# Threshold search of an expert router: two candidates counted on VectorE and one on ScalarE, over the upper and lower bits as whole floats

## What was changed

The bits are shifted right by 14 and turned into floats (whole numbers), and 8 rounds search the upper 16 bits. Then the weights are rebuilt as (upper - found) * 2^14 + lower, and 7 rounds search the lower 14. The candidates are floats, a half below the whole number. In each round VectorE counts two candidates as before, and ScalarE counts the third: it sums the signs of (limit - value), and TensorE turns that sum into a count with a second matrix of -0.5 and a constant added by one more matmul. The totals are compared, weighted with the unit of the round and summed by one VectorE operation, where there were two, and one addition makes the next candidates. The ScalarE part stands ahead of its weight splits. Constants for the rounds are filled by GpSimd at the start (67 small fills, where there were 90).

```diff
@@ gpsimd, at the start
             for n in range(DIGITS):
-                unit = 1 << (TOP_BIT - 1 - 2 * n)
+                left = (HIGH if n < HIGH else DIGITS) - 1 - n
+                size = float(4 ** left)
+                nc.gpsimd.memset(unit[:, n:n + 1], size)
                 for d in range(3):
-                    nc.gpsimd.memset(digits[:, n, d:d + 1], (d + 1) * unit)
-                    ins = nc.gpsimd.memset(swaps[:, n, d:d + 1], (d + 1) * unit | ((d + 1) * unit >> 2))
-            ins.then_inc(plink_s, 1)
+                    nc.gpsimd.memset(drop[:, n, d:d + 1], (d + 1) * size * 0.75 if left else d + 0.5)
+                    if n in (0, HIGH):
+                        nc.gpsimd.memset(first_cand[:, n // HIGH, d:d + 1], (d + 1) * size - 0.5)
+            nc.gpsimd.memset(rows_all[:, :], float(P * 2 * P // E // 2)).then_inc(plink_s, 1)
@@ scalar
             nc.scalar.activation(ahead[:, :], half_neg[0:1, :], ACT.Silu)
 
+            for n in range(DIGITS):
+                act.wait_ge(val_d, 1 if n < HIGH else 2)
+                if n not in (0, HIGH):
+                    act.wait_ge(cand_d, n)
+                limit = first_cand[:, n // HIGH, 2:3] if n in (0, HIGH) else cand[:, 2:3]
+                with nc.allow_low_precision(reason="whole numbers up to 256 are exact"):
+                    nc.scalar.activation(side[:, :], val[:, :], ACT.Sign, bias=limit, scale=-1.0, accum_out=cnt_a[:, :])\
+                        .then_inc(cnta_d, 1)
+
@@ vector
-            for d in range(3):
-                ins = V.memset(cand[:, d:d + 1], (d + 1) << (TOP_BIT - 1))
-            link(ins)
             dve.wait_ge(r_pe, 1)
-            link(V.tensor_copy(valT[:, :], bank[0][:, 0:2 * P]))
-            for n in range(DIGITS):
-                for d in range(3):
-                    ins = V.tensor_scalar(hit[:, d, :], valT[:, :], cand[:, d:d + 1].bitcast(F32), 0.0, ALU.is_ge,
+            bits = bank[0][:, 0:2 * P].bitcast(I32)
+            link(V.tensor_scalar(valI[:, :], bits, LOW_BITS, None, ALU.arith_shift_right))
+            V.tensor_copy(val[:, :], valI[:, :]).then_inc(val_d, 1)
+            dve.wait_ge(val_d, 1)
+
+            def count_round(n):
+
+                limits = first_cand[:, n // HIGH, :] if n in (0, HIGH) else cand[:, :]
+                for d in range(2):
+                    ins = V.tensor_scalar(hit[:, d, :], val[:, :], limits[:, d:d + 1], 0.0, ALU.is_ge,
                                           ALU.add, accum_out=cnt[:, d:d + 1])
                 ins.then_inc(cnt_d, 1)
-
-                TT(base[:, :], cand[:, :], swaps[:, n, :], ALU.bitwise_xor)
+                V.tensor_tensor(below[:, :], limits, drop[:, n, :], ALU.subtract)
+
+            def settle_round(n, out):
+
                 dve.wait_ge(tot_d, n + 1)
-                V.scalar_tensor_tensor(beats[:, :], bank[1][:, 0:3], float(CAP), digits[:, n, :],
-                                       ALU.is_ge, ALU.mult).then_inc(wonf_d, 1)
-                dve.wait_ge(wonf_d, n + 1)
-                RED(won[:, :], beats[:, :], AX, ALU.max).then_inc(won_d, 1)
+                V.scalar_tensor_tensor(beats[:, :], bank[1][:, 0:3], float(CAP), unit[:, n:n + 1].to_broadcast([P, 3]),
+                                       ALU.is_ge, ALU.mult, accum_out=won[:, :]).then_inc(won_d, 1)
                 dve.wait_ge(won_d, n + 1)
-                TT(cand[:, :], base[:, :], won[:, :].to_broadcast([P, 3]), ALU.bitwise_or).then_inc(cand_d, 1)
+                w = out.shape[1]
+                V.tensor_scalar(out, below[:, 0:w], won[:, 0:1], None, ALU.add).then_inc(cand_d, 1)
                 dve.wait_ge(cand_d, n + 1)
 
-            V.tensor_scalar(thr_sel[:, :], sel_e[:, :], cand[:, 0:1].bitcast(F32), None, ALU.mult).then_inc(r_dve, 1)
+            for n in range(HIGH):
+                count_round(n)
+                if n == 0:
+                    link(V.tensor_scalar(restI[:, :], bits, (1 << LOW_BITS) - 1, None, ALU.bitwise_and))
+                if n == 1:
+                    V.tensor_copy(rest_v[:, :], restI[:, :])
+                settle_round(n, cand[:, :])
+
+            link(V.tensor_scalar(val[:, :], val[:, :], cand[:, 0:1], float(1 << LOW_BITS), ALU.subtract, ALU.mult))
+            V.tensor_tensor(val[:, :], val[:, :], rest_v[:, :], ALU.add).then_inc(val_d, 1)
+            dve.wait_ge(val_d, 2)
+            for n in range(HIGH, DIGITS):
+                count_round(n)
+                if n == HIGH:
+                    link(V.tensor_copy(thr_h[:, :], cand[:, 0:1]))
+                    link(V.tensor_scalar(thr_h[:, :], thr_h[:, :], LOW_BITS, None, ALU.logical_shift_left))
+                settle_round(n, cand[:, :] if n < DIGITS - 1 else thr_l[:, :])
+
+            link(TT(thr_l[:, :], thr_l[:, :], thr_h[:, :], ALU.bitwise_or))
+            V.tensor_scalar(thr_sel[:, :], sel_e[:, :], thr_l[:, 0:1].bitcast(F32), None, ALU.mult).then_inc(r_dve, 1)
@@ tensor
             for n in range(DIGITS):
                 pe.wait_ge(cnt_d, n + 1)
-                MM(bank[1][:, 0:3], same_e[:, :], cnt[:, :], start=True, stop=True).then_inc(tot_d, 1)
+                MM(bank[1][:, 0:2], same_e[:, :], cnt[:, :], start=True, stop=True, skip_group_check=True)
+                MM(bank[1][:, 2:3], ones_b[0:1, :], rows_all[:, :], start=False, stop=False, skip_group_check=True)
+                pe.wait_ge(cnta_d, n + 1)
+                MM(bank[1][:, 2:3], same_n[:, :], cnt_a[:, :], start=False, stop=True, skip_group_check=True)\
+                    .then_inc(tot_d, 1)
```

More of the change, by code:

```diff
@@ L51 @@
 DIGITS = (TOP_BIT + 1) // 2
+HIGH = 8
+LOW_BITS = 2 * (DIGITS - HIGH)
 NV = 2
@@ L187, in build_program @@
         wgt = sb("wgt", [P, NT, E])
[L188 to L192, removed]
+        cand, below = sb("cand", [P, 3]), sb("below", [P, 3])
+        won, beats = sb("won", [P, 1]), sb("beats", [P, 3])
+        unit = sb("unit", [P, DIGITS])
+        drop = sb("drop", [P, DIGITS, 3])
+        first_cand = sb("first_cand", [P, 2, 3])
+        cnt, cnt_a = sb("cnt", [P, 2], BF16), sb("cnt_a", [P, 1], BF16)
+        thr_h, thr_l = sb("thr_h", [P, 1], I32), sb("thr_l", [P, 1], I32)
+        same_n, rows_all = sb("same_n", [P, P], BF16), sb("rows_all", [1, 1], BF16)
         thr_sel, thr_b = sb("thr_sel", [P, E]), sb("thr_b", [P, E])
@@ L253, in build_program @@
         big = [sb(f"big{i}", [P, NT, E]) for i in range(8)]
-        valT = sb("valT", [P, 2 * P])
-        hit = sb("hit", [P, 3, 2 * P], BF16)
+        valI, val = sb("valI", [P, 2 * P], I32), sb("val", [P, 2 * P])
+        restI, rest_v = sb("restI", [P, 2 * P], I32), sb("rest_v", [P, 2 * P])
+        hit = sb("hit", [P, 2, 2 * P], BF16)
+        side = sb("side", [P, 2 * P], BF16)
         reset = sb("reset", [P, 2 * E, NT])
@@ L310, in build_program @@
         r_dve, r_act, r_pe = sem("r_dve"), sem("r_act"), sem("r_pe")
-        cnt_d, tot_d, wonf_d, won_d, cand_d = (sem(n) for n in ("cnt_d", "tot_d", "wonf_d", "won_d", "cand_d"))
+        cnt_d, cnta_d, tot_d, won_d, cand_d, val_d = (sem(n) for n in ("cnt_d", "cnta_d", "tot_d", "won_d", "cand_d", "val_d"))
         pre_d = sem("pre_d")
@@ L756, in mod_rows @@
                     V.tensor_copy(same_e[:, :], same_f)
+                    V.tensor_scalar(same_n[:, :], same_f, -0.5, None, ALU.mult)
                     return
```

## The computation

```python
probs = softmax(xf @ router_w.T)            # 4096 x 8
topw, topi = top_k(probs, 2)
topw = topw / (topw.sum(-1, keepdims=True) + 1e-06)
order = lexsort((-fw, fe))                  # by expert, then by falling weight
keep = rank < capacity                      # capacity = 640, per expert
eo = einsum('ecf,efd->ecd', silu(g) * u, wd)
out = zeros.at[st].add(gathered * (sw * keep)[:, None])
```

## Where the time went without the edit

| what | us |
|---|---|
| time, median of 3 runs (lowest, highest) | 642.36 (642.09, 642.84) |
| the profiled execution: time | 644.53 |
| the profiled execution: span in the trace | 642.6 |
| PE busy in the span | 556.0 (87%) |
| DVE busy in the span | 454.5 (71%) |
| ACT busy in the span | 317.5 (49%) |
| from 224.45 to 256.77, the 15 rounds: length | 32.32 |
| PE, DVE, ACT busy in that stretch | 2.81, 27.59, 1.65 |
| granted TensorE clock in that stretch, share of full speed | 0.50 |

### One profiled run, no edit

The page is one execution under the profiler, slowest core; times in us unless marked ns, Lnnn a source line. Parts: engine busy times, 40 slices in busy tenths (PEclk is TensorE's granted clock), DMA queues, the critical chain, the costliest instruction groups (busy, mean ns, idle before and its releaser), DMA issues.

```text
span 642.6 us, 13343 instructions
## 1 busy us (share of the span) xinstructions
PE 556.0 (87%) x3857; PEld 516.4 (80%) x3857; DVE 454.5 (71%) x1261; ACT 317.5 (49%) x719; POOL 270.6 (42%) x429
## 2 busy tenths in 40 slices
PE   5999889999899400289999999999999999999993
PEld 4677678988777300179999999999999999999993
DVE  4677879998777788877666777668667676666441
ACT  4688768887444500035444544445445444454331
POOL 5788747786678400313017035052070170351321
PEclk9999989999999555579999999999999999999997
DMA  5322268744555640151716627336257066270312
GB/s 170 99 81 66 76 175 260 222 139 133 182 188 188 200 120 1 33 149 51 217 33 124 180 65 156 102 92 151 77 110 204 23 132 173 73 150 2 42 17 24
DMA packets 92470, 75.16 MB, mean 117 GB/s; under 512 B 12156, under 2 KB 89094, under 8 KB 92424
## 3 DMA queue, kind: packets, MB, share of 16 engines
q1 hardware_dynamic: 82344, 57.39, 29.9%
q0 software_dynamic: 8992, 15.90, 13.2%
q10 hardware_dynamic: 1088, 1.31, 0.6%
HBM read 52.41 MB, written 22.16 MB: 116 GB/s over the span
## 4 chain that ended last, share of the span: by engine, by line
PE 60%; DVE 14%; issue 4%; DMA 3%; POOL 2%; ACT 2%; SPq 1%; DVEq 0%; POOLq 0%; ACTq 0%
PE bank L1421 29%; PE bank L1435 13%; PE bank L1456 4%; DVE hit L945 3%; PE bank L1234 2%; PE bank L1333 2%; PE bank L1471 2%; PE bank L1397 1%; DMA mod_all<-mod_store 1%; DVE x L908 1%; DMA w_raw<-wd 1%; PE bank L1313 1%; DVE st L910 1%; PE bank L1378 1%; PE bank L1288 1%
## 5 line engine op out<-in xcount | busy, mean ns | idle before, releaser
L524 POOL DMA_INDIRECT xg<-h_rows,g_idx x40 | 44.1, 1102 | 246.8 <-DVE g_idx L1051 237.1
L1421 PE MATMUL bank<-xT_h,w_h 128*128 128x320 f32 x448 | 140.3, 313 | 1.7 <-DVE xT_l L1080 1.2
L1421 PE MATMUL bank<-xT_l,w_h 128*128 128x320 f32 x448 | 138.6, 309 | 0.0
L1421 PE MATMUL bank<-xT_h,w_l 128*128 128x320 f32 x448 | 138.3, 309 | 0.0
L687 ACT CAST hid_h<-hid 128x320 fp32r<-128x320 f32 x112 | 51.5, 460 | 90.5 <-DVE hid L1108 84.5
L534 POOL DMA_INDIRECT out<-yo,s_idx x40 | 67.1, 1677 | 58.7 <-DVE yo L1173 26.6
L1421 PEld LDWEIGHTS bank<-xT_h,w_h 128*128 128x128 f32 x448 | 84.7, 189 | 3.3 <-issue 2.0
L1421 PEld LDWEIGHTS bank<-xT_l,w_h 128*128 128x128 f32 x448 | 84.6, 189 | 0.0
L1421 PEld LDWEIGHTS bank<-xT_h,w_l 128*128 128x128 f32 x448 | 84.5, 189 | 0.0
L683 ACT ACTIVATE act_g<-bank 128x320 f32<-128x320 f32 x112 | 48.8, 436 | 68.8 <-PE bank L1421 65.8
L1108 DVE TENSOR_TENSOR hid<-act_g,bank 128x320 f32<-128x320 f32 x112 | 54.3, 485 | 38.2 <-ACT act_g L683 36.5
(11 more groups left out here) (201 smaller groups left out, 1277.2 us busy)
## 6 DMA issues: line engine op xcount, KB each, us to landing
w_raw<-wg SPq DMA_DIRECT2D x32, 256.0 KB, 3.7
w_raw<-wu SPq DMA_DIRECT2D x32, 256.0 KB, 4.8
w_raw<-wd SPq DMA_DIRECT2D x16, 512.0 KB, 6.0
x_in<-x SPq DMA_DIRECT2D x32, 128.0 KB, 2.1
q_store<-qT SPq DMA_DIRECT2D x32, 128.0 KB, 2.0
q_in<-q_store SPq DMA_DIRECT2D x32, 128.0 KB, 2.1
x_re<-x SPq DMA_DIRECT2D x32, 128.0 KB, 2.1
out<-x SPq DMA_DIRECT2D x32, 128.0 KB, 2.0
```

Of the source, the lines that this page charges most:

```text
L524: nc.gpsimd.indirect_dma_start(out=xg[par][:, a, :], out_offset=None, in_=h2_rows, in_offset=bass.IndirectOffsetOnAxis(ap=g_idx[par][:, a: ...
L1421: last = MM(bank[2 * h + m][:, 0:HCAP], W[i][:, f, at:at + P], XT[j][:, k, cols], start=n == 0, stop=n == 3 * KC - 1)
```

## Measured

About level: a run takes 0.23% less time than it did.

The ratio of the time after to the time before is 0.9977, with a 95% interval from 0.9967 to 0.9988: 1.5 us less (0.8 to 2.1), from 20 runs each with medians of 643.25 us before and 642.11 us after (the medians alone differ by 1.1). The change makes the kernel faster, by 0.23% and not by the 0.62% of the forecast.

What follows compares the result with a forecast made beforehand. The prediction took the search's serial rounds to be alone on the path; 5.9 us saved in 15 rounds, less about 1.9 us added around them, gave 4.0 us less: 638.4 us, between 636.8 and 640.6.

Steps and rivals of the forecast that it cites:

- The search alone is on the path, and what it gains reaches the end nearly whole.: Fifteen search rounds, 32.3 us: nothing else runs on the path there, and everything behind, to the first expert's matmuls, waits.
- One count of three goes, 0.40 us, and ScalarE's is hidden.: Each round's counting: VectorE loses about 0.40 of 1.30 us; ScalarE's count hides behind the two left, about 0.9.
- the way to the other side: Each round's counting: ScalarE's count takes about 1.45 us instead of 0.7 and ends it; about 644.5 us, no separate chance.
- The merged weighting and sum leaves 0.05 us a round.: After each round's totals: one operation and hand-over saved, 0.19 us, less 0.15 for a readout and scalar operand.
- Two more tiny matmuls cost 0.06 us a round.: TensorE's adding of the counts each round: one more tiny matmul costs 0.03 us, so two cost 0.06.
- The added passes cost 1.9 us.: Around the rounds: first pass 0.4 us, rebuilt values 0.9, lower bits 0.3, small threshold operations 0.25; about 1.9 together.
- The sum.: Whole search: net 0.39 us a round, 5.9 for 15 rounds, less about 1.9 of added work; 4.0 us less.

## Afterwards

### Why the prediction was wrong

The direction was right, and so was the view of what bounds the kernel there; the size was not: 4.0 us less were forecast and 1.5 (0.8 to 2.1) measured. The main cause of the small outcome is that the matmul which adds the constant for ScalarE's count uses one partition and stands between two matmuls of 128 partitions. It holds the totals back by 0.18 us in each of 15 rounds, 2.7 us. With that matmul spread over 128 partitions, and nothing else changed, a round took 1.69 us instead of 1.87, the search was 5.4 us shorter than in the kernel before instead of 2.7, and the kernel 3.7 us faster than the kernel before (2.4 to 5.0). What gain there was came from ScalarE's count: with all three counts back on VectorE and the rest of the change kept, the time was that of before (0.6 us less to 1.5 more).

- **The search alone is on the path, and what it gains reaches the end nearly whole.** Right in the trace: from the end of the search to the first activation of the experts 23.80 us before and 23.71 after, and from there to the end 362.02 and 361.78. In the timed runs it is right only roughly. In six kernels with an altered search the time moved with the search (from 3.5 us longer, measured 5.1 more, to 6.15 us shorter, measured 5.8 less), but it was off by 0.4 to 3.1 us, and the five that search with floats all gained less than their search did.
- **One count of three goes, 0.40 us, and ScalarE's is hidden.** Right: from the first count to the first matmul 0.94 us instead of 1.35. ScalarE took 0.61 us with its readout and was done 0.28 us early. This also disposes of the way to the other side, a ScalarE count of 1.45 us. The signs needed no other table: the last table load on ScalarE stands ahead of the search in both kernels, at 220.85 us after, with none between the signs and the experts' Silu. The Trainium skill, "ScalarE: Activation LUTs", section "Table sets: the hidden batching unit", says that cheap functions, such as relu and copy, are part of every set of tables. In this trace Sign behaved like one of them: it needed no load of its own.
- **The merged weighting and sum leaves 0.05 us a round.** Too small: it leaves 0.115. With three counts on VectorE and everything else of the change the round was 2.04 us, and 2.155 before. The readout is 0.08 us and overlaps the operation that it belongs to; the addition with an operand by partition takes 0.23 us, where the operation that it replaced took 0.16.
- **Two more tiny matmuls cost 0.06 us a round.** This step failed. They cost 0.23: from the first matmul to the comparison (of the totals with 640) it was 0.46 us, where it had been 0.23. The 0.03 us came from a row with four matmuls of 128 partitions each, and is right for such a matmul: with the one-partition matmul folded away, the second one started 0.04 us behind the first, and with the constant over 128 partitions the round was 0.05 us longer (1.69) than with both added matmuls moved ahead of VectorE's counts (1.64). It does not hold for the one with a single partition. The two of them added to the old kernel cost the same 0.23 us a round, and 5.1 us of time (3.0 to 7.2). Of 15 times 0.17 us, this term is 2.6 us off.
- **The added passes cost 1.9 us.** Somewhat too much: 1.5 us. Before the rounds 0.32, in the middle 0.85, the lower bits and the threshold's halves in the waits 0.15, at the end 0.18.
- **The sum.** Forecast for the search 4.0 us less; measured 2.74. The matmuls took away 2.6 us of the forecast gain; the merged operation gave back 1.0 and the cheaper passes 0.4 (the rest is rounding). So by luck two errors to the other side hid half of the one that counts.
- **What stays open.** Between the search's 2.74 us and the timed 1.5 us lie 1.2 us (0.6 to 1.9) whose cause is not known. ScalarE's six weight splits, moved behind the search, are not the reason: VectorE first read one 11 us after the search (the prediction had some 9), and the old search with these splits moved measured 0.5 us less than before (1.4 less to 0.5 more). With the second 128x128 matrix alone the old search measured 0.3 us more (0.7 less to 1.4 more), which leaves that open. With both it was 1.2 us more (0.1 to 2.2). The same gap is in other kernels with the new search: with the constant over 128 partitions 5.4 us of search gave 3.7 (2.4 to 5.0), and with the constant folded into the first matmul 5.8 gave 2.7 (1.4 to 4.0); with the added matmuls moved ahead 6.15 gave 5.8 (4.2 to 7.4), which shows no gap. That speaks for a small loss that these kernels share, but does not show one, as the times scatter by as much: the old kernel with two matmuls added lost 5.1 us (3.0 to 7.2) where its search lost 3.5. Single traces can't find it: the time at which attention hands over to the search varies by 2.7 us between kernels that hardly differ there, later where the granted clock fell to 0.50 for a few us within attention.

### What to carry to other kernels

A price read from a row holds for the form of that row: before a tiny matmul is priced by its neighbours, compare the number of partitions too, and give a constant's matmul the partitions of the matmuls around it. In a chain of short steps, ask which input of a step comes last, and do all that the early inputs allow ahead of it: with ScalarE's count and the constant added first, the same work took 3.4 us less of search than the changed kernel, and the kernel was 5.8 us faster than the kernel before (4.2 to 7.4).

When work goes to another engine in a latency-bound loop, count what its result needs to be joined: here the join, done badly, took back more than half of the count that was saved (0.23 of 0.41 us).

### What the runs showed of the hardware that was not expected

At the 1.2 GHz level (granted clock 0.50) a matmul with 1 to 3 columns and 128 partitions started 0.02 to 0.05 us behind another of its kind, with other weights each time. A one-partition matmul started 0.12 us behind a matmul of 128 partitions, and the next one of 128 partitions 0.11 to 0.12 us behind it, in two kernels with different weights and inputs, with and without a wait between them (the changed kernel, and the old one with two matmuls added). Only one partition and 128 were tried, and only at this clock.

The Trainium skill, "TensorE: Matmul & The Clock Gate", section "Step-by-step: what each phase is for", says of the weight load that its timing scales with the columns and that the row count does not matter. The trace agrees for the length of a load: 0.10 us with one row, 0.10 to 0.12 with 128. When the load could start is another matter: 0.12 us behind the one before it with one row between loads of 128, and 0.02 us behind it with 128 rows everywhere, which made the round 1.87 and 1.69 us long. The Trainium skill, "TensorE: Matmul & The Clock Gate", section "Wait — 56ns, not 53.3ns?", gives about 25 ns as the least distance between two starts, however few the columns; the 0.02 to 0.05 us here, at half the clock, agree within the 0.01 us of the rows.

A sum over 256 elements cost ScalarE a readout of 0.19 us behind an activation of 0.51 (0.61 us in all), and VectorE one of 0.09 us, which its next operation does not wait for: counts of 0.48 us followed each other every 0.40.
